# A fused language tower on one core: norm groups 1 and 2 of the second sequence moved ahead of the mixing

### What is the reference?

```python
h = tower(x)                                   # 6 layers: heads, norm, feed-forward, norm
y = layernorm(h)                               # per token, over 256 features
q, k, v = y @ w_q, *split(y @ w_kv)
local  = softmax(q_bucket @ k_neighbours.T) @ v_neighbours            # heads 0..3
R      = softmax(relu(concat(sum q, sum k per bucket) @ sort_w))      # heads 4..15
sorted = softmax(q_bucket @ concat(R @ k, k).T / 8) @ concat(R @ v, v)
h = h + concat(local, sorted) @ w_out + b_out
h = h + experts(layernorm(h) * g + b)          # top 2 of 7, and one shared
```

### What does the change do?

On ScalarE, `read_mixed` is cut into its three parts; roots 1 and 2 are taken after the routing weights are read, group 1 is normalised between the mixed keys and the mixed values, group 2 after the values, and the high parts of both follow. The high part of group 3 goes ahead of step 7's second exponent. On TensorE both groups are turned back ahead of the mixing and turned forward after it, ahead of attention's products. On VectorE the statistics of group 2 go ahead of the second block of probabilities, the low part of group 2 ahead of the attended low parts, and the low part of group 3 ahead of step 7's second block of maxima.

```diff
--- before.py
+++ after.py
@@ -1069,17 +1069,21 @@
             act.wait_ge(r_neg_done, n + 1)
             act.activation(r_log[:], r_log[:], ACT.Exp, bias=r_small[:, 1:2], accum_out=r_small[:, 2:3]).then_inc(r_exp_done, 1)
 
-        def read_mixed(n):
+        def read_routes(n):
             act.wait_ge(r_turned, n + 1)
             act.activation(r_t[:], quad[:, 3, 2 * P:3 * P], ACT.Copy).then_inc(r_ready, 1)
             for h in range(2):
                 ins = act.activation(r_wide[:, :, :, h], quad[:, 3, 3 * P:4 * P].rearrange("p (r u) -> p r u", r=2), ACT.Copy, scale=halves[:, h:h + 1])
             ins.then_inc(r_ready, 1)
+
+        def read_mixed_keys(n):
             for at in range(4):
                 act.wait_ge(mix_done, n * 8 + (at + 1))
                 h, first = at % 2, (at // 2) * 8
                 act.activation(mixed_keys.rearrange("p (m h u) -> p h m u", h=2, u=NB)[:, h, first:first + 8, :],
                                quad[:, at, :].rearrange("p (m u) -> p m u", u=NB), ACT.Copy).then_inc(mix_read, 1)
+
+        def read_mixed_values(n):
             for at in range(4):
                 act.wait_ge(mix_done, n * 8 + (at + 5))
                 r, first = at // 2, (at % 2) * 8
@@ -1136,7 +1140,9 @@
                     read_turned(nxt)
                     read_logits(n)
                     sorting_exponent(n)
-                    read_mixed(n)
+                    read_routes(n)
+                    read_mixed_keys(n)
+                    read_mixed_values(n)
                 continue
             if mixes(nxt):
                 read_sums(n)
@@ -1153,22 +1159,25 @@
                 read_turned(nxt)
                 if with_values(i):
                     read_values(nxt // 2)
+                read_routes(n)
                 if before_switch(i):
                     root_next(1)
+                    root_next(2)
+                read_mixed_keys(n)
+                if before_switch(i):
                     normalise_next(1)
-                read_mixed(n)
+                read_mixed_values(n)
                 if before_switch(i):
+                    normalise_next(2)
                     high_next(1)
-                    root_next(2)
-                    normalise_next(2)
+                    high_next(2)
                     read_attended(i)
-                    high_next(2)
                     root_next(3)
                     normalise_next(3)
                     continue
             elif nxt < N:
+                high_next(3)
                 exponent(i, 1)
-                high_next(3)
                 read_values(nxt // 2)
                 read_projection(nxt, 0)
                 read_projection(nxt, 1)
@@ -1208,6 +1217,7 @@
                 pe.wait_ge(s_read, units_before(i + 1))
             elif g == 3:
                 pe.wait_ge(y_summed, SG + 2)
+                pe.wait_ge(xn_ready, SG + 3)
             else:
                 pe.wait_ge(turned_read, sort_number(i + 1) * 4 + g * 2)
             for t in range(GT):
@@ -1455,17 +1465,17 @@
                     project_values(nxt // 2)
                 if before_switch(i):
                     back_next(1)
+                    back_next(2)
                 mix(nxt)
                 if before_switch(i):
                     forward_next(1)
-                    back_next(2)
+                    forward_next(2)
             elif nxt < N:
                 project_values(nxt // 2)
                 project(nxt, 0)
                 project(nxt, 1)
             attend(i, (0, 1))
             if before_switch(i):
-                forward_next(2)
                 back_next(3)
         out(N - 1)
 
@@ -1611,23 +1621,23 @@
             less_maximum(i, 0)
             if i:
                 add_out(i - 1, 0, 8)
+            if switches(i):
+                low_next(3)
             less_maximum(i, 1)
             if before_switch(i):
                 statistics_next(0)
-            if switches(i):
-                low_next(3)
             probabilities(i, 0)
             if mixes(nxt) and not local:
                 sorting(sort_number(nxt))
             if before_switch(i):
                 low_next(0)
                 statistics_next(1)
+                statistics_next(2)
             probabilities(i, 1)
             if before_switch(i):
                 low_next(1)
-                statistics_next(2)
+                low_next(2)
                 low_attended(i)
-                low_next(2)
                 statistics_next(3)
                 continue
             if local:
```

### Where does the old version spend its time?

The page is one execution under the profiler, slowest core; times in us unless marked ns, Lnnn a source line. Parts: engine busy times, 40 slices in busy tenths (PEclk is TensorE's granted clock), DMA queues, the critical chain, the costliest instruction groups (busy, mean ns, idle before and its releaser), DMA issues. The chain is left out here.

```text
span 2991.8 us, 54574 instructions
## 1 busy us (share of the span) xinstructions
PE 2748.5 (92%) x21122; PEld 2382.5 (80%) x21122; DVE 1919.9 (64%) x3116; ACT 1477.5 (49%) x2446; POOL 614.6 (21%) x524
## 2 busy tenths in 40 slices
PE   4899999999999999985789987889896999999997
PEld 4788888888888888875678767677786888899997
DVE  3577777777777777774755756955656443445452
ACT  1565556556556655554345454344453333454542
POOL 5011111111111111111100100110102153144543
PEclk8999999999999999996989999999996799999998
DMA  7200000000000000000423222323232121233431
GB/s 162 65 11 11 11 7 11 11 11 11 11 11 7 11 11 11 11 0 18 121 86 99 81 81 91 82 86 114 66 116 74 43 47 35 41 96 93 94 90 26
DMA packets 137935, 154.16 MB, mean 52 GB/s; under 512 B 10871, under 2 KB 113246, under 8 KB 134200
## 3 DMA queue, kind: packets, MB, share of 16 engines
q1 hardware_dynamic: 115232, 128.97, 14.1%
q0 software_dynamic: 16560, 16.89, 4.0%
q10 hardware_dynamic: 5992, 6.12, 0.6%
HBM read 99.52 MB, written 57.70 MB: 53 GB/s over the span
## 5 line engine op out<-in xcount | busy, mean ns | idle before, releaser
L309 ACT ACTIVATE t_h<-t_ps_h,t_b 128x512 f32<-128x512 f32 x384 | 266.0, 693 | 473.2 <-issue 389.9
L584 DVE TENSOR_TENSOR t_h_lo<-t_h,t_h_hi 128x512 fp32r<-128x512 f32 x384 | 265.9, 692 | 137.2 <-ACT t_h_hi L310 136.3
L423 PE MATMUL t_ps_h<-t_a_hi,t_w_hi 128*128 128x512 f32 x768 | 313.8, 409 | 12.8 <-ACT t_h_hi L310 11.1
L424 PE MATMUL t_ps_h<-t_a_hi,t_w_lo 128*128 128x512 f32 x768 | 301.2, 392 | 0.0
L436 PE MATMUL t_ps_y<-t_h_hi,t_w_hi 128*128 128x512 f32 x768 | 300.0, 391 | 0.0
L437 PE MATMUL t_ps_y<-t_h_hi,t_w_lo 128*128 128x512 f32 x768 | 299.2, 390 | 0.0
L310 ACT ACTIVATE t_h_hi<-t_ps_h,t_b 128x512 fp32r<-128x512 f32 x384 | 264.4, 688 | 0.0
L2049 PE MATMUL e_ps<-e_f_hi,e_w_hi 128*128 (+2 forms) x704 | 251.6, 357 | 0.0
L2051 PE MATMUL e_ps<-e_f_hi,e_w_lo 128*128 (+2 forms) x704 | 249.0, 354 | 0.0
L2050 PE MATMUL e_ps<-e_f_lo,e_w_hi 128*128 (+2 forms) x704 | 249.0, 354 | 0.0
L428 PE MATMUL t_ps_h<-t_a_lo,t_w_hi 128*128 128x512 f32 x768 | 237.4, 390 | 0.0
(11 more groups left out here) (291 smaller groups left out, 6694.6 us busy)
## 6 DMA issues: line engine op xcount, KB each, us to landing
e_w_stage<-in_we SPq DMA_DIRECT2D x64, 384.0 KB, 3.1
a_v_by_tile<-a_own_rows SPq DMA_DIRECT2D x40, 512.0 KB, 5.7
a_own_rows<-a_v_two SPq DMA_DIRECT2D x16, 1024.0 KB, 6.8
t_w_stage<-in_wf SPq DMA_DIRECT2D x56, 256.0 KB, 2.6
a_mixed_rows<-a_k_bk SPq DMA_DIRECT2D x12, 1024.0 KB, 4.8
a_v_by_tile<-a_mixed_rows SPq DMA_DIRECT2D x24, 512.0 KB, 7.8
rows_for<-t_fill ACTq DMA_DIRECT2D x5, 910.0 KB
e_xr<-rows_for SPq DMA_DIRECT2D x7, 650.0 KB
```

Of the source, the lines that this page charges most:

```text
L309: act.activation(h32[:, m % 2, :], ps_h[:, m % 2, :], ACT.Relu, bias=b1[:, l, m:m + 1])
L423: pe.matmul(ps_h[:, m % 2, :], w1(w_hi, par, kc, m), a_hi[:, b, kc, :], start=(kc == 0), stop=False)
L424: pe.matmul(ps_h[:, m % 2, :], w1(w_lo, par, kc, m), a_hi[:, b, kc, :], start=False, stop=False)
L584: dve.tensor_tensor(h_lo[:, m, :], h32[:, m % 2, :], h_hi[:, m, :].bitcast(F32), ALU.subtract).then_inc(h_lo_ready, 1)
```

### How long did it take before?

| | before |
|---|---|
| time, median of 3 (lowest to highest) | 2989.02 us (2982.32 to 2991.78) |
| the profiled execution, its time and span | 2993.5 us, 2991.8 us |
| PE busy in the span | 92% |
| DVE, ACT, POOL busy | 64%, 49%, 21% |
| granted TensorE clock, mean | 0.954 |
| stretch 1757 to 1834 us (from the end of step 5's output to the second sequence's value projection), PE busy | 50.56 of 77 us |
| granted clock in 1782 to 1796 us, and 1796 to 1834 us | 0.71, 0.87 |

### What was expected?

TensorE is limited by a ScalarE and VectorE chain in about 77 us, standing 8.11 us before the value projection. Pieces of 5.3 and 2.3 us make 7.6, clock 1 to 2 more; about 7 us stay: 2982 us, 2974 to 2990.

### Did it help?

Run time stayed within half a per cent, down by 0.47%.

The changed kernel takes 2971.96 us (median of 5 runs, 2970.39 to 2978.02) beside 2989.02 us for the kernel before (5 runs, 2982.32 to 2993.72). The ratio is 0.9953, with a 95% interval of 0.9938 to 0.9969: 14.0 us of 2989.02 less, with 9.3 to 18.5 us allowed by the interval. A second set of five runs gave 0.9960 (0.9946 to 0.9974), that is 12.0 us of 2988.38.

A forecast was written before the change was run, and what follows sets the result against it.

The forecast's parts named there:

- The first piece: Step 7: group 3's low part starts at 1826.66 instead of 1831.94, its high part moved ahead of the second exponent; 5.3 us.
- The second piece: Step 6: group 2's low part moved from ahead of group 3's statistics, group 3 normalised some 5 us sooner; 2.3 us count.
- the cap: Step 6's output projection: the scores ahead of it end only 2.27 us before its start, so 2.3 us count.
- The clock: TensorE: a shorter standstill may spare it a low clock, 1 to 2 us.
- The discount: Whole stretch: some of the gain will be lost in waits not seen, so about 7 us stay.
- the three outcomes: Kernel time: faster by over 0.3% at 0.36, within 0.3% at 0.59, slower at 0.05.
- The feared way to slower: Second root waits long for group 2's statistics; key reads, products and all behind slide over 7.6 us; about 2999 us.

The follow-up runs named there:

- run 29: Not a run label: the kernel before, unchanged, was run 29 times on one chip and took 2978.23 to 2995.57 us.

### Why the prediction had the mechanism right and the size too small

**The main cause of the outcome.** The second sequence's value projection on TensorE, which needs all four norm groups, begins about 9 us sooner: 68.46 and 68.37 us after step 6's bucket sums in two profiles of the changed kernel, 77.17 and 77.79 us in two of the kernel before. (Times here count from those bucket sums, which lie ahead of everything that was changed.) What stood ahead of the projection was a chain on ScalarE and VectorE, and two separate pieces of it went. With step 7's order alone changed (group 3's high and low parts ahead of the second exponent and the second maxima) the projection began after 71.25 and 71.90 us, so 5.9 us sooner by the means; that kernel's ratio to the kernel before was 0.9975. With the regrouping of norm groups 1 and 2 alone it began after 74.01 us, 3.5 us sooner, with a ratio of 0.9981. The two add to 9.4 us against 9.1 us for both together. So the larger part came from the order in step 7, which the title does not name. With a higher clock right behind it, the earlier start accounts for 10.8 us of the 14.0 and 12.0 us that the two sets of runs show.

**The first piece, group 3's low part starting as the last output is added: right in size, too narrow in its reason.** 5.3 us were forecast. In the kernel before the low part started 5.28 us after the last addition, in the kernel after 0.08 us before its recorded end, so 5.36 us went. With both engines' order in step 7 put back, and the regrouping kept, the wait ahead of the projection was 8.10 us again. The prediction put the late start down to ScalarE's exponent only. VectorE's own second maxima also stood between the last addition (1826.66) and the low part, until 1829.04, so ScalarE's order alone would by these rows bring 2.9 of the 5.3 us; this is an estimate, and it was not tried. VectorE's order cannot be changed alone: the low part would wait for the high part, that for the exponent ahead of it, and the exponent for the maxima behind the low part.

**The second piece, group 3 normalised sooner, of which 2.3 us count: right in kind, a little small.** Taking group 2's low part out from ahead of group 3's statistics was to let ScalarE normalise group 3 some 5 us sooner; step 6's output projection waits for that, but cannot start before the scores ahead of it on TensorE have ended, 2.27 us before its start. Group 3 was normalised 5.1 us sooner (53.85 against 58.97 us). The output projection started 3.0 us sooner (57.98 against 61.00 us), now with no wait behind the scores, so the cap was read rightly; the scores themselves also began 0.3 us sooner and ran 0.4 us shorter. In the second profiles of both kernels they began 0.8 us sooner and ran 0.3 us longer, so the shorter run is not the change's. Another 0.4 us went between the start of the outputs and their last addition.

**The clock, put at 1 to 2 us without a row to show it: right in size, but not sure to come.** From the value projection's start to the first read of step 8's queries behind it took 14.88 and 14.96 us before and 13.16 and 13.17 us after, so 1.7 us; the granted clock of its first 4 us went from about 0.5 (1.2 GHz) to 1.00 (2.4 GHz). With step 7's order alone it was 0.60 in one profile and 1.00 in the other. The Trainium skill ("TensorE: Matmul & The Clock Gate", Part 1) says that "the default state is throttled, and activity releases the throttle", and calls the length of a slow start run-variable, speaking of a kernel's start. The three projections that began after a wait of 8.1 us and ran at half clock agree with the first; two profiles of one kernel that differ after waits of 3.06 and 2.77 us would fit the second, in the middle of a kernel.

**The discount was the step that failed.** The prediction added 7.6 us and 1 to 2 us of clock, 8.6 to 9.6 us in all, and then kept about 7 us because something would be lost in waits it did not see. Nothing was lost on the way to that first read of the queries: there the change is worth 10.8 us by the means of two profiles each (81.58 against 92.40 us), and none of it is paid back behind: from that read to the end of the span took 1142.9 and 1146.7 us before, 1140.3 and 1139.7 us after. So the likeliest case of 2982 us was too high. The median of 2971.96 us lies 2 us below the range that was given, 2974 to 2990; that of the second five runs, 2976.53 us, lies inside it. Of the three outcomes the likeliest, within 0.3%, was not the one that came: the ratio is 0.9953.

**The feared way to slower began and cost nothing.** The prediction feared that the second root would wait long for group 2's statistics and push all behind it back by more than was won. It did wait 2.39 us, ahead of the key reads, and attention's products started 2.3 us later (40.91 against 38.62 us), some 2 us as forecast. But the low parts of groups 1 and 2 were done meanwhile, and the attended low parts began 0.2 us sooner than before (47.88 against 48.11 us). The mixing's start was 26.86 instead of 29.62 us from the bucket sums, 2.8 us sooner, and that lead was gone by the start of the products.

**What stays open.** The two ratios say 14.0 and 12.0 us, with 9.3 to 18.5 and 7.8 to 16.1 us allowed; the stretch explains 10.8, which both intervals hold. In step 13, which no edit touches, two profiles of the kernel before took 48.57 and 48.71 us at a mean clock of 0.93, and two of the kernel after 45.35 and 45.07 us at 1.00. That would be 3.4 us more. But with step 7's order alone it took 46.87 us (0.96) and 44.78 us (1.00), and with the regrouping alone 46.81 us at 0.93, so the same mean clock goes with times 1.8 us apart. Whether the shift in time makes the higher clock likelier there, or chance or the chip put it so, is not settled. The first pair of profiles differs by 15.5 us in span, of which 2.5 us lie ahead of every changed instruction.

### What carries over to other kernels?

Where the busiest engine stands idle for a chain on two others, look for work in their queues that the chain does not need and that sits between two of its links: moving an exponent and two passes of maxima by one place, on both engines at once, took some 5 us out of an 8.1 us wait. Before moving work on one engine alone, follow the waits through the other's queue: here one of the two moves, made alone, would have left each engine waiting for the other. Count such pieces from one common event to the next that the busy engine waits for. A discount for losses that no row shows made the forecast worse here; that is one case. Do not read a gain of 0.5% from the spans of two profiles: seven profiles here reached an unchanged point at times that lie 7.5 us apart.

### What did the runs show of the hardware?

The granted clock differs between executions of one program. The kernel before, run 29 times on one chip, had mean granted clocks from 0.950 to 0.958 and took 2978.23 to 2995.57 us; the fastest run had the highest clock and the slowest the lowest. Seven profiles, of four kernels, reached step 6's bucket sums, with the same instructions ahead of them, between 1751.40 and 1758.92 us; how much of that is the clock's was not worked out.

A wait of about 3 us ahead of the projection was followed by half clock once (after 3.06 us) and by full clock three times (after 2.77 us); a wait of 8.1 us was followed by half clock in three of three. In the one case the output projection ahead of the wait had run at full clock from its start (1.00 in its first 3 us), in the three others it had begun at half clock (0.50 to 0.67). That is four and three cases, no rule.

A table load for the root on ScalarE, between the routing weights' read and the first root of the kernel after, took 1.28 us, with no gap on either side:

```profile
1780.97 0.64 ACT L1076 ACTIVATE a_r_wide<-a_quad,a_halves 128x128 f32<-128x128 f32 x2
1781.62 1.28 ACT L1012 ACT_TABLE_LOAD   x1
1782.91 0.21 ACT L1012 ACTIVATE a_norm_next<-a_norm_next 128x4 f32<-128x4 f32 x1
```

The Trainium skill ("ScalarE: Activation LUTs", What ACT_TABLE_LOAD costs) puts such a switch at 1.28 us of load and 1.38 us of drain. The load agrees; the drain does not show here.

Within step 7's scores TensorE stood 2.5 to 3.6 us in the middle of the second block, with no releaser that the profile shows, in each of seven profiles, and 2.3 to 2.7 us at the like place in step 6. What it waits for was not tried.
